# Rotating regions for Q and K and another order of attention work, in a three-kind attention with routed experts

### What is the reference?

```python
qkv = x @ qkv_w.T                       # x: 8 x 1024 x 256; 16 heads of 16
q, k, v = ...                           # rotary on q and k
outs.append(_sdpa(q[:, :6], k[:, :6], v[:, :6], 1.0 / math.sqrt(HD)))          # causal softmax
outs.append(_hyp_attn(q[:, 6:10], k[:, 6:10], v[:, 6:10], curvature))          # hyperbolic
outs.append(_sdpa(qn, kn, v[:, 10:], math.sqrt(HD)))                           # cosine
y = concat(outs) @ proj_w.T + proj_b
x = _layernorm(x + y)
# hyperbolic: arg = max(-curv * inner, 1 + 1e-7); dis = sqrt(1/curv) * arccosh(arg)
#             scores = 1 / (eps + dis) + causal mask
# experts: tokens of batch element 0 (1024 of them), top 2 of 8 experts, 256 -> 1024 -> 256, gelu
x = _layernorm(x + _ffn(x))             # the other elements only get the bias
```

### Which lines change?

- Q and K lie in four regions of four heads. From turn to turn the groups change regions: the hyperbolic group of the next turn goes where group 0 was, group 0 where group 1 was, group 1 where the hyperbolic group was; group 2 stays. Hyperbolic heads are then loaded first, once the first 12 value products are done; the loads of group 1 are not split in two runs, and its three rows of ones come from DRAM each turn.
- The regions depend on the turn, so SyncE and TensorE run the turns unrolled instead of in a loop; VectorE and GpSimd take one turn out of the loop.
- The table `work` is another: the value products of a step are one slot earlier, the hyperbolic units start at listed slots instead of at equal distances, their argument pieces and chain have other distances, and row maxima, projection and layer norm stand elsewhere.
- The normalised rows go to `x_mid` for batch element 0 alone; for the others the bias waits for the normalisation and not for that store.
- The experts' weights of one tile come in two transfers instead of four.

```diff
+def region(b, g):
+    at = {0: 0, 1: 1, 2: 2, 3: 3}
+    for _ in range(b):
+        at = {3: at[0], 0: at[1], 1: at[3], 2: at[2]}
+    return at[g]
+
+def slot_of(b, h):
+    g = next(g for g, heads in enumerate(GROUPS) if h in heads)
+    return 4 * region(b, g) + BLOCKS[BLOCK_OF[g]].index(h)
...
-        VALUES = 2
+        VALUES = 1
...
-            ready = LEAD + SPAN * n // (NU - 1)          # LEAD, SPAN = 12, 122
+        READY = (17, 35, 49, 67, 87, 99, 118, 134)
+        SPREAD = (6, 3, 2, 2, 3, 1, 2, 1)
+        CHAIN = (('square', 0), ('log_square', 3), ('root', 3), ('add_root', 5), ('log_sum', 12), ('log_distance', 14), ('inverse', 17), ('row_bias', 20))
...
-            span = 2 * len(args) if n else 8
+            span = SPREAD[n] * len(args) if n else SPREAD[n]
...
-            put(ready, ("square", n))
-            put(ready + 4, ("log_square", n))
-            put(ready + 6, ("root", n))
-            put(ready + 8, ("add_root", n))
-            put(ready + 13, ("log_sum", n))
-            put(ready + 15, ("log_distance", n))
-            put(ready + 17, ("inverse", n))
-            put(ready + 19, ("row_bias", n))
-            for k in range(4):
-                put(ready + 20 + 2 * k, ("hyp_exp", n, k))
-            for part, turned in ((0, 27), (1, 32)):
+            for kind, at in CHAIN:
+                put(ready + at, (kind, n))
+            for k, at in enumerate((22, 24, 27, 28)):
+                put(ready + at, ("hyp_exp", n, k))
+            for part, at in enumerate((33, 36)):
...
-        ROUNDS = (((4, 5), 1, 2, 7), ((0, 1, 2, 3), 2, 9, 12))
+        ROUNDS = (((4, 5), 1, 3, 6), ((0, 1, 2, 3), 2, 9, 11))
...
                 sp.wait_ge(valued.sem, valued.before(b, 11))
-                heads(0)
+                heads(3)
                 if not first:
                     values(0)
-                hold(sp, valued.sem, valued.before(b, 23), sp_passed)
+                sp.wait_ge(valued.sem, valued.before(b, 23))
+                heads(0)
+                values(1)
+                sp.wait_ge(wide_full.sem, wide_full.before(b, wide[last_argument]))
                 heads(1)
-                values(1)
-                hold(sp, wide_full.sem, wide_full.before(b, wide[last_argument]), sp_passed)
-                heads(3)
...
-            with nc.Fori(1, B, engines=[pe.engine], hint_back_edge=True) as b:
+            for b in range(1, B):
                 turn(b)
...
                 elif kind == "mid_out":
-                    rows_out(d, x_mid, 0, mid_sent)
+                    if is_routed(d):
+                        rows_out(d, x_mid, 0, mid_sent)
...
                 elif kind == "add_bias":
-                    dve.wait_ge(mid_sent.sem, mid_sent.at(d))
+                    if is_routed(d):
+                        dve.wait_ge(mid_sent.sem, mid_sent.at(d))
+                    else:
+                        dve.wait_ge(normed.sem, normed.at(d, 0))
```

More of the change, by code:

```diff
@@ L558, in _ @@
             pool.wait_ge(padded, 2)
-            pool.memset(ahead["K"][KR:KR + 3, 0:N_DOT, :], 1.0).then_inc(ahead["ones"], 1)
+            pool.memset(ahead["K"][KR:KR + 3, slot_of(0, 0):slot_of(0, 3) + 1, :], 1.0).then_inc(ahead["ones"], 1)
             pool.wait_ge(ahead["ones"], 1)
@@ L602, in _, with head_loads @@
             low(B - 1, 3)
-def head_loads(g, runs, b, qk_parts, t_parts, Qb, Kb):
-    found, block = [], BLOCK_OF[g]
+def region(b, g):
[6 more added lines that the diff above has]
+    return 4 * region(b, g) + BLOCKS[BLOCK_OF[g]].index(h)
+def head_loads(g, b, qk_parts, t_parts, ones, Qb, Kb):
+    found, block, s0 = [], BLOCK_OF[g], 4 * region(b, g)
+    if g == 1:
+        found.append((g, Kb, KR, KR + 3, (slot_of(b, N_DOT - 2), slot_of(b, N_DOT - 1) + 1, ones)))
     for qk, buf, order in ((0, Qb, QPART), (1, Kb, KPART)):
         for r, part in enumerate(order):
[L611 to L615, removed]
+            src = qk_parts[b:b + 1, qk, part, 2 * BR * block:2 * BR * (block + 1), :]
+            found.append((g, buf, r * HD, (r + 1) * HD, (s0, s0 + 4, src.rearrange("o (d h) t -> d (o h) t", d=HD))))
     if g == 3:
@@ L618, in head_loads @@
             for buf, first, order in ((Qb, 0, QPART), (Kb, N_HYP, KPART)):
-                found.append((g, buf, KR + i, KR + i + 1,
-                              (HYP0, COS0, t_parts[bass.ds(b, 1), order[i], first:first + N_HYP, :])))
+                found.append((g, buf, KR + i, KR + i + 1, (s0, s0 + 4, t_parts[b:b + 1, order[i], first:first + N_HYP, :])))
     return found
-HEAD_RUNS = {0: ((12, 16),), 1: ((4, 6), (10, 12)), 3: ((HYP0, COS0),), 2: ((0, 4),)}
 class Experts:
     ROWS, NGROUP, NW, HALVES, NF = 4, -(-NTILE // 4), 4, 2, FF // P
-    HOME = (6144, 7168), (2048, 5120), (3072, 4096), (0, 1024)
+    HOME = [region(B - 1, g) * 2 * FF for g in (0, 1, 3, 2)]
     def __init__(self, ctx, nc, io, x_mid, route, lent):
@@ L673, in load @@
         e = sp.value_load(self.route["own"][0:1, t:t + 1], min_val=0, max_val=NE - 1)
[L674 to L678, removed]
+        for m, w in enumerate((self.w1, self.w2)):
+            sp.dma_start(w[:, self.HOME[i]:self.HOME[i] + 2 * FF],
+                         self.io["w12"][bass.ds(e, 1), :, 2 * m * FF:2 * (m + 1) * FF]
+                         .rearrange("o p f -> (o p) f")).then_inc(self.w_here[i], 16)
     def load_rows(self, sp, k):
@@ L717, in first @@
             pe.wait_ge(self.xt_ready, t + 1)
-            pe.wait_ge(self.w_here[i], 64 * (t // self.NW + 1))
+            pe.wait_ge(self.w_here[i], 32 * (t // self.NW + 1))
         if y >= 3:
@@ L725, in first @@
                 m = pe.matmul(self.hid[y % 3][:, k * P:(k + 1) * P],
-                              self.w1[:, self.HOME[i][c] + f * P:self.HOME[i][c] + (f + 1) * P],
+                              self.w1[:, self.HOME[i] + c * FF + f * P:self.HOME[i] + c * FF + (f + 1) * P],
                               self.xT[:, t % 2, c, :], start=(c == 0), stop=(c == CK - 1))
@@ L735, in second @@
         for f in range(self.NF):
-            at = self.HOME[i][f // 4] + f % 4 * C
+            at = self.HOME[i] + f * C
             m = pe.matmul(self.yp[:, 0:C], self.hT[t % 2][:, f, :], self.w2[:, at:at + C],
@@ L922, in attend @@
                 work[u][VALUES + 1 if u < NQ else 0].append(("sums", 2 * ((u - 1) // 12) + ((u - 1) % 12 == 11)))
-        LEAD, SPAN = 12, 122
         wrapped = set()
@@ L931, in put @@
             work[at // NSLOT][at % NSLOT].append(item)
-        for n in range(NU):
-            ready = LEAD + SPAN * n // (NU - 1)
+        READY = (17, 35, 49, 67, 87, 99, 118, 134)
+        SPREAD = (6, 3, 2, 2, 3, 1, 2, 1)
+        CHAIN = (('square', 0), ('log_square', 3), ('root', 3), ('add_root', 5), ('log_sum', 12), ('log_distance', 14), ('inverse', 17), ('row_bias', 20))
+        for n, ready in enumerate(READY):
             args = [("argument", n, k, pc) for k, seg in enumerate(segments(n)) for pc in range(len(seg[3]))]
-            span = 2 * len(args) if n else 8
+            span = SPREAD[n] * len(args) if n else SPREAD[n]
             for a, item in enumerate(args):
                 put(ready - span + a * span // len(args), item)
-            put(ready, ("square", n))
-            put(ready + 4, ("log_square", n))
-            put(ready + 6, ("root", n))
-            put(ready + 8, ("add_root", n))
-            put(ready + 13, ("log_sum", n))
-            put(ready + 15, ("log_distance", n))
-            put(ready + 17, ("inverse", n))
-            put(ready + 19, ("row_bias", n))
-            for k in range(4):
-                put(ready + 20 + 2 * k, ("hyp_exp", n, k))
-            for part, turned in ((0, 27), (1, 32)):
+            for kind, at in CHAIN:
[3 more added lines that the diff above has]
+            for part, at in enumerate((33, 36)):
                 for q in range(len(turns(n, part))):
-                    put(ready + turned + q, ("turn", n, part, q))
+                    put(ready + at + q, ("turn", n, part, q))
             if n % 2:
                 for part in range(2):
-                    put(ready + 38 + part, ("hyp_values", HYP_TILES[n - 1 + part]))
-        ROUNDS = (((4, 5), 1, 2, 7), ((0, 1, 2, 3), 2, 9, 12))
+                    put(ready + 40 + part, ("hyp_values", HYP_TILES[n - 1 + part]))
+        ROUNDS = (((4, 5), 1, 3, 6), ((0, 1, 2, 3), 2, 9, 11))
         MAXIMA = [[(h, i, pc, s0, w) for h in hs for i in range(NT) for pc, (s0, w) in enumerate(pieces(i))]
@@ L969, in columns_of @@
             return hs[0] * NT, (hs[-1] + 1) * NT
-        SUMS = {0: 119, 1: 123, 2: 143, 5: 149, 6: 153, 7: 157, 3: 178, 4: 181}
+        SUMS = {0: 119, 1: 123, 2: 147, 5: 149, 6: 149, 7: 163, 3: 178, 4: 179}
+        ROWS, PROJECT, STATISTICS = (40, 48, 55, 62, 73, 83, 90, 98), (42, 53, 56, 66, 81, 87, 95, 100), (49, 54, 65, 74, 84, 90, 96, 103)
         for n, at in SUMS.items():
             put(at, ("turn_sums", n))
-        put(41, ("unstage",))
+        put(45, ("unstage",))
```

(49 more changed lines are left out.)

### Where does the old version spend its time?

How to read it: one execution, slowest core, us unless ns; L and a number is a source line. 1 busy time by engine, 2 the same in 40 slices (tenths; PEclk the granted TensorE clock), 3 DMA queues, 4 the chain that set the end, 5 groups by cost and what they waited for, 6 DMA issues and landing times.

```text
span 1949.9 us, 38980 instructions
## 1 busy us (share of the span) xinstructions
PE 1614.1 (83%) x13082; PEld 908.0 (47%) x13082; DVE 1201.2 (62%) x3014; ACT 1392.6 (71%) x1460; POOL 755.3 (39%) x369
## 2 busy tenths in 40 slices
PE   7999958876986897799779977986898699779993
PEld 4655623333443443344344433443444344369992
DVE  6877846635865686477557765765685577532234
ACT  2655648896887888788878887887889788851220
POOL 3344244434343544353335435343534365530003
PEclk9999959988997998799889989998998899889997
DMA  4699850363044305500650155054306510368893
GB/s 156 214 240 275 229 165 12 88 93 73 9 70 95 78 2 88 138 18 2 110 122 13 27 98 119 2 76 99 69 2 110 124 35 30 121 210 277 285 331 102
DMA packets 75633, 214.94 MB, mean 110 GB/s; under 512 B 18048, under 2 KB 27520, under 8 KB 69600
## 3 DMA queue, kind: packets, MB, share of 16 engines
q1 hardware_dynamic: 66256, 179.10, 37.2%
q0 software_dynamic: 9200, 33.43, 5.6%
HBM read 143.88 MB, written 68.58 MB: 109 GB/s over the span
## 4 chain that ended last, share of the span: by engine, by line
PE 31%; issue 14%; DVE 9%; ACT 9%; POOL 7%; DMA 6%; SPq 3%; DVEq 0%; POOLq 0%; ACTq 0%
PE a_o L1222 5%; PE a_w L1267 4%; POOL a_Z L1495 4%; PE a_s L737 4%; PE a_s L725 4%; PE a_s L1207 4%; SPq L1125 3%; DVE xm L1739 3%; POOL a_R L1492 3%; DMA K<-t_parts 2%; PE a_w L1235 2%; PE a_w L1311 2%; ACT a_Z L1422 2%; DMA x_mid<-xm 2%; ACT a_PT L1404 2%
## 5 line engine op out<-in xcount | busy, mean ns | idle before, releaser
L1404 ACT ACTIVATE a_PT<-a_s 128x1024 f32<-128x1024 f32 (+3 forms) x576 | 459.6, 809 | 152.8 <-PE a_s L1210 88.7
L1495 POOL TENSOR_TENSOR a_Z<-a_Z,a_R 128x2182 f32<-128x2182 f32 x64 | 290.2, 4535 | 450.2 <-ACT a_R L1416 443.3
L1207 PE MATMUL a_s<-Q,K 96*128 96x512 bf16 (+7 forms) x1152 | 330.6, 352 | 97.8 <-ACT a_PT L1404 75.2
L1492 POOL TENSOR_TENSOR a_R<-a_Z 128x2182 f32<-128x2182 f32 x64 | 245.0, 3828 | 241.7 <-DVE a_Z L1607 205.9
L1615 DVE TENSOR_REDUCE a_mx<-a_w 128x1 f32<-128x512 f32 (+2 forms) x576 | 307.2, 550 | 44.2 <-PE a_w L1235 37.9
L1607 DVE TENSOR_SCALAR_CACHE_REDUCE a_Z<-a_w 128x512 f32<-128x512 f32 (+7 forms) x384 | 202.8, 528 | 123.0 <-PE a_w L1250 74.3
L1222 PE MATMUL a_o<-a_PT,a_V 128*32 128x512 f32 (+3 forms) x1536 | 183.9, 555 | 78.6 <-ACT a_PT L1404 47.7
L1267 PE MATMUL a_w<-ident,a_R 128*128 128x128 f32 (+1 forms) x1152 | 207.2, 307 | 39.5 <-DVE a_PTh L1661 19.7
L1661 DVE COPY a_PTh<-a_w 128x512 f32<-128x512 f32 (+1 forms) x256 | 158.4, 622 | 107.0 <-PE a_w L1267 105.1
L1235 PE MATMUL a_w<-K,Q 96*128 96x512 bf16 (+2 forms) x576 | 188.9, 334 | 26.1 <-DVE a_mx L1615 10.5
L1207 PEld LDWEIGHTS a_s<-Q,K 99*128 99x128 bf16 (+1 forms) x1152 | 111.4, 103 | 193.9 <-ACT a_PT L1404 109.8
(11 more groups left out here) (170 smaller groups left out, 2613.0 us busy)
## 6 DMA issues: line engine op xcount, KB each, us to landing
qk_parts<-pm SPq DMA_DIRECT2D x128, 192.0 KB, 3.4
Q<-in_w SPq DMA_DIRECT2D x46, 512.0 KB, 6.2
K<-in_w SPq DMA_DIRECT2D x46, 512.0 KB, 7.2
Q<-qk_parts SPq DMA_DIRECT2D x144, 128.0 KB, 5.2
K<-qk_parts SPq DMA_DIRECT2D x144, 128.0 KB, 8.0
v_rows<-p_vt SPq DMA_DIRECT2D x8, 2048.0 KB, 10.3
a_V<-v_rows SPq DMA_DIRECT2D x24, 512.0 KB, 7.8
xm<-in_xt SPq DMA_DIRECT2D x8, 1024.0 KB, 8.8
```

Source lines behind the costliest of these rows:

```text
L1207: m = pe.matmul(sB[x % 2][:, i, 0:w], Kb[0:r, h, P * j:P * j + P], Qb[0:r, h, t0:t0 + w], start=True, stop=not diag)
L1404: act.activation(PT[:, u % 2, 2 * k:2 * k + 2, 0:w], sB[x % 2][:, :, 0:w], ACT.Exp, scale=scale_of(GROUPS[g][2 * k])).then_inc(prob.sem, 1)
L1492: pool.tensor_tensor(r, z, z, ALU.mult).then_inc(z_sq.sem, 1)
L1495: pool.tensor_tensor(z, z, r, ALU.add).then_inc(z_sum.sem, 1)
```

### How long did it take before?

| | us |
|---|---|
| time, median of three runs | 1945.61 |
| the profiled execution's own time | 1951.51 |
| its span | 1949.9 |
| TensorE matmuls busy | 1614.1 (83%) |
| ScalarE busy | 1392.6 (71%) |
| VectorE busy | 1201.2 (62%) |
| GpSimd busy | 755.3 (39%) |
| mean granted TensorE clock (share of full speed) | 0.917 |

### What did the forecast say?

The prediction took waits in the queues' fixed order, not one engine's work, to bound a turn. Store 26 us and hyperbolic load 14 us made 40 us, nothing for spacing: 1945.6 - 40 = 1905 us, range 1860 to 1955.

### Did it help?

New time over old: 0.9631, so faster.

The changed kernel took 1872.97 us (median of four runs, 1872.35 to 1873.37) beside 1944.97 us before: ratio 0.9631, 95% interval 0.9600 to 0.9663, so 72 us less. The forecast was 1905 us within 1860 to 1955.

What follows compares the result with a forecast made beforehand.

Steps and rivals of the forecast that it cites:

- the turn ends by waits in the order of the queues: Middle turns of attention: no engine is full (ScalarE busy 158, TensorE 152 of 190 us); waits in fixed queue order end turns.
- leaving out the x_mid store: Store of normalised rows, needed only for batch 0: seven of eight go, some 3.8 us each, 26 us less.
- the rotated regions: Hyperbolic heads' Q and K load most of a turn earlier; TensorE's waits, about 2 us a turn, give 14 us.
- The sum of both, 40 us: Store and hyperbolic load together: 40 us directly visible; chain pieces give 88 us as upper bound if nothing else takes over.
- the spacing of the units: Respaced units should even out ScalarE's queue, but 75 us of score waits are not plainly removed; counted as nothing.
- The way to a longer time: Value products ahead of second score pair: ScalarE waits half of 0.64 us in 288 steps, 92 us more, 1998 us.
- two weight transfers a tile for the experts: Experts' weights arrive in half as many transfers; that end is bound by TensorE, so nothing was counted.

### Why the forecast's time held and its sum did not

The main cause of the 72 us is the new slots of the hyperbolic units in the order of work: the listed starts of the units and the stretched chain of instructions inside each, together. With these alone on the old kernel the time fell from 1949.32 to 1904.26 us, ratio 0.9771 (0.9736 to 0.9805), some 45 us. Neither half does it: the stretched chain alone gave a ratio of 0.9996, the listed starts alone 1.0427. The whole new table alone gave 57 us (ratio 0.9704); the 12 us beyond the units belong to the slots of value products, row maxima, projection and layer norm together, which no kernel parts.

What the two do together can be read at the heads of the queues. A unit's chain passes from ScalarE to GpSimd, back, and to VectorE, and each engine takes its instructions in order, so an instruction that comes before its input stops all behind it. VectorE's wait for the chain's inverse, at the row bias that is worked out from it, and ScalarE's wait for GpSimd's add were 119 us over the span before, 150 us (130.4 + 20.0) with the starts alone, 33 us (28.3 + 4.7) with starts and chain, 21 us in the changed kernel. In the last two VectorE also stands for the inverse at a unit's argument, 36.7 and 32.8 us, which it did not before; with that they are 70 and 54 us. The Trainium skill says of this, on the page "PSUM — Partial Sum Buffer", section "Engine vs sequencer instructions": "ScalarE/VectorE/GpSimdE queues are strict FIFO." The trace agrees: VectorE stood 130.4 us in 57 waits at that one line when only the starts were moved.

These waits alone do not set the time, though. With the stretched chain alone they fell to 10 us, the middle of each turn got 4.2 us shorter (133.8 to 129.6), and its first and last eighth, where by the trace the last unit's chain, the layer norm and the load of the hyperbolic heads meet, got 4.3 us longer (47.7 to 52.0). With the listed starts as well, the edge is 44.1 and the middle 131.3; with the whole change 38.9 and 132.4. So 8.8 of the 10.2 us that a turn lost in the end lie at its edge. That the meeting at the edge is the reason is read from the trace; no kernel isolates it.

TensorE's granted clock does not explain the gain: over the traced executions it was 0.917 of full speed before and 0.912 after. It does blur what the parts cost. With the chain, the value products or the starts moved alone it was 0.896, 0.894 and 0.885, and TensorE's matmuls were busy 151.7, 152.2 and 157.9 us a turn, against 150.1 before. Executions of the unchanged kernel differ with it as well: of 25, the nine at 0.920 or more have a median of 1940 us, the eight at 0.915 or less one of 1951 us. So the zero of the chain, the 21 us of the value products and the 83 us of the starts are what each did together with its clock; the two were not separated.

Point by point:

- **That the turn ends by waits in the order of the queues and not by an engine's work: right.** ScalarE's busy time in a turn hardly moved (151.7 to 153.4 us in turns of 181.6 and 171.4 us), its standing fell from 30 to 18 us.
- **That leaving out the x_mid store gives 26 us, by VectorE's 15.0 us of waiting in four turns: wrong.** With the store left out and nothing else changed, the time was the same (ratio 1.0000, 0.9970 to 1.0030). The wait disappeared and the turn did not follow (its last eighth was 26.0 us and then 25.8): VectorE came earlier to the small variance instruction of the layer norm, while GpSimd's add of 4.8 us was running, and stayed in it until the add was over, up to 3.95 us against 1.03 before. Over the span the store's waits fell from 26.4 to 3.4 us and this line grew from 6.5 to 25.7.
- **That the rotated regions give 14 us, by TensorE's waits for the hyperbolic load: the size was near, the place was not.** 8.0 us in five waits are 1.6 us each and 11 us over seven, not 14. Regions and loads alone gave 0.59% (0.28 to 0.90), 11 us as well, but by the trace from turn 1, where one wait had been 10.8 us; the later turns were 1.6 us longer there, at a lower granted clock (0.90 against 0.92). With the new table and the old regions the first eighth of a turn was already 17.7 us (21.7 before), since the first unit starts 7 slots later and the load has landed.
- **The sum of both, 40 us: mis-sized.** Both together with the old table gave a ratio of 0.9949, 10 us.
- **That the spacing of the units gives nothing: wrong, and the largest miss.** ScalarE's waits for scores did stay, as the forecast said (75.4 and 75.9 us in 760 us of attention), and it looked no further; the waits of VectorE and ScalarE inside the units' chain, 119 us over the span, were the ones that starts and distances together cut (to 70 us), and the units' slots alone gave 45 us. That the forecast's 1905 us came within 32 us of the time is in part luck: 30 of its 40 us did not come, and the gain of the table, which it left out, made up for them and more.
- **The way to a longer time, value products ahead of the second pair of scores: its mechanism was real, its price was not.** Alone they cost 1.06% (0.72 to 1.41), about 21 us, with ScalarE's waits for scores up from 68.3 to 94.2 us in 683 us; the forecast had set 92 us for it. Its 0.64 us a step divides the time of 1536 of the matmuls by all 288 steps; with the other 768, which took 86.3 us, a step has 0.94 us, and half of that would have been 135 us, still further off. Beside the new units the sign turns: putting the value products back in the changed kernel costs 13 to 19 us. The trace shows where: over turns 2 to 6 the earlier value products add 46 us of waits for the second pair of scores on the old table and take 14 us from the first pair, beside the new units they add 26 and take 38. Why the first pair gains more there was not isolated.
- **That two weight transfers a tile for the experts change nothing: not shown to be wrong, and not isolated.** The part after the last exponential was 227.5 us before. It is 220.4 us in the changed kernel and 220.3 with the table alone, which keeps four transfers, so beside the new table they bring nothing that is seen. On the old table the two kernels with two transfers and the rotated regions have 224.2 and 222.4 us, in one trace each.

Left open is how the 14 us between the table alone (0.9704) and the whole change (0.9631) are shared by the regions and the store. The trace points to the store: turns 2 to 6 differ by 2.7 us, the seventh eighth alone by 3.2 us (26.3 to 23.1), and there VectorE stood 5.3 us a turn for it in the kernel with the table alone. In the changed kernel that wait is gone in all turns but the first, and the variance instruction is 2.1 us a turn longer, which leaves the same 3.2 us. No kernel with the whole change but the old store was run.

### What carries over to other kernels?

In a program of several in-order engines a wait seen in the profile is not a gain in store: taking away 15 us of VectorE's waiting moved nothing, since the engine then came to its next work while another held it up, and 119 us of waiting in one chain became 10 without moving the time. Before summing waits, look at what the engine will run into when it comes earlier and where the chains of neighbouring stages meet, and take starts and distances as one decision: here each half alone cost or gave nothing, and both together gave 45 us. A choice measured alone (the earlier value products, 21 us dearer) may have the other sign beside the rest.

### What was not expected of the hardware?

VectorE's normalisation of 256 columns takes 405 ns, but one in each of seven turns took 3.9 us, when it began beside GpSimd's square of 2,182 columns. Before:

```profile
L1739 DVE TENSOR_SCALAR xm<-xm,a_mv,a_rs x128: 393/405/3918, 590.3 to 1900.9; 128x256 f32<-128x256 f32 x128
```

```profile
773.82 3.85 POOL L1492 TENSOR_TENSOR a_R<-a_Z 128x2182 f32<-128x2182 f32 x1 [4.26 <-DVE a_Z L1607]
773.90 4.56 DVE L1739 TENSOR_SCALAR xm<-xm,a_mv,a_rs 128x256 f32<-128x256 f32 x3
```

With the units' slots alone the two did not meet, and the same line is

```profile
L1734 DVE TENSOR_SCALAR xm<-xm,a_mv,a_rs x128: 398/406/415, 573.1 to 1847.2; 128x256 f32<-128x256 f32 x128
```

The Trainium skill, page "SBUF — State Buffer", section "SBUF: two separate sides", says that a VectorE instruction in a two-port mode and GpSimd contend for one pair of ports, an exclusive lock held for a whole instruction, while the other blocks. The trace agrees in that the normalisation began just after GpSimd's instruction and ended only when its 3.85 us were over; the mode it ran in is not shown. It is no cause of the gain here, since in the changed kernel the longest is 3,920 ns again. But it is where the gain of the left-out store went: with that alone, the layer norm's variance instruction over 128x8, 0.17 us by itself, took 3.7 to 3.95 us in six turns, each time until GpSimd's add was over.
